# Decay factors of half 0 over three PSUM banks, later copies of z, and another split of the y sums in an eight-core Trainium2 kernel

## The diff under test

Rounds 2 to 15 take their decays in turn in banks 3, 6 and 7 (rounds 0 and 1 keep 6 and 7, half 1 keeps 7 and 6), and a decay waits for the scan that last read its bank. The four copies of z of half 1 go behind the decays n = 2 to 5, not behind n = 0 to 3. In half 0, block 3 is pooled in states 3, 7, 11, 15 instead of in all eight odd states; the other four are summed. In half 1, block 3 of states 9, 11, 13, 15 was added on VectorE and is summed now, so its separate join at the end falls away and the sum begins in PSUM with y's first term. C of half 1 is turned behind the fourth W_dt product instead of behind the first.

```diff
--- before.py
+++ after.py
@@ -100,8 +100,18 @@
 
 
     ROUNDS, HROUNDS, UPAIRS, BRING, SCALED = NH * S, 3, 4, 3, 6
-    A_BANKS, TURN_BANKS, SUM_BANKS = (6, 7), (4, 5), ({1: 0, 2: 1, 3: 2}, {1: 3, 3: 2})
+    A_BANKS, TURN_BANKS, SUM_BANKS = ((6, 7), (3, 6, 7), (7, 6)), (4, 5), ({1: 0, 2: 1, 3: 2}, {1: 3, 3: 2})
     YT_BANKS, OUT_BANKS, DOWN0_BANKS = ((0, 0), (0, 1)), ((1, 1), (6, 7)), (4, 5)
+
+    def decay_bank(n):
+
+        m = n - 2 * DTL
+        return A_BANKS[0][n % 2] if m < 0 else A_BANKS[2][n % 2] if n >= S * DTL else A_BANKS[1][m % 3]
+
+    def decay_bank_read(n):
+
+        before = [m for m in range(n) if decay_bank(m) == decay_bank(n)]
+        return before[-1] + 1 if before else 0
 
     def way(q, j):
 
@@ -109,16 +119,14 @@
         if j == 0:
             return "added"
         if h == 0:
-            return "pooled" if j == 3 and state % 2 else "summed"
-        if j == 3 and state >= S // 2 and state % 2:
-            return "added"
+            return "pooled" if j == 3 and state % 4 == 3 else "summed"
         return "pooled" if j == 2 else "summed"
 
     TURNS = (0, 1, 3, 2)
     ORDER = [(q, j) for q in range(ROUNDS) for j in TURNS]
     ADDED, SUMMED, POOLED = ([qj for qj in ORDER if way(*qj) == name] for name in ("added", "summed", "pooled"))
     TO_SCALE = [qj for qj in ORDER if way(*qj) != "added"]
-    MIXED = ((0, 3), (1, 3))
+    MIXED = ((0, 3),)
     TILE_ORDER = (0, 1, 3, 2, 4, 5, 6, 7)
     AT_BENT = (29.0, 29.5, 30.0, 30.5)
     AT_YG = (17.5, 18.2, 18.9)
@@ -1075,13 +1083,13 @@
                 h, s = divmod(q, S)
                 for d in range(DTL):
                     n = q * DTL + d
-                    if n >= 2:
-                        wait(h_ready, n - 1)
+                    if decay_bank_read(n):
+                        wait(h_ready, decay_bank_read(n))
                     if s == 0:
                         wait(dt_ready[h], d + 1)
-                    a_ready.step(A(whole(A_BANKS[n % 2]), dt_t[:, d, half_cols(h)], ACT.Exp, scale=a_neg[:, s:s + 1]))
-                    if q == 0:
-                        keep_z(TH + d)
+                    a_ready.step(A(whole(decay_bank(n)), dt_t[:, d, half_cols(h)], ACT.Exp, scale=a_neg[:, s:s + 1]))
+                    if 2 <= n < 2 + TH:
+                        keep_z(TH + n - 2)
                     if d == 0 and q >= 2:
                         scale_states(q - 2, 2)
                     if d >= 2 and q:
@@ -1489,7 +1497,7 @@
                 if h == 0:
                     wait(z_ready, i + 1)
                 if (h, j) in MIXED:
-                    wait(y_joined, h + 1)
+                    wait(y_joined, 1)
                 elif way(end, j) == "summed":
                     wait(y_summed, SUMMED.index((end, j)) + 1)
                 elif way(end, j) == "pooled":
@@ -1526,14 +1534,12 @@
                     if q == 2:
                         wait(d_psum[1], TH)
                     first = carry[:, s, d:d + 1] if h else 0.0
-                    h_ready.step(V.tensor_tensor_scan(h_r[q % HROUNDS][:, d], whole(A_BANKS[n % 2]),
+                    h_ready.step(V.tensor_tensor_scan(h_r[q % HROUNDS][:, d], whole(decay_bank(n)),
                                                       u_r[n // 2 % UPAIRS][:, d % 2], first, ALU.mult, ALU.add))
                     if q and d == 1:
                         add_y(q - 1, 0)
                         if q == S:
                             gate(0)
-                    if q and d == 2 and (q - 1, 3) in ADDED:
-                        add_y(q - 1, 3)
                     advance(parts, q + (d + 1) / DTL)
             advance(parts, DONE - 1)
 
@@ -1541,7 +1547,6 @@
             add_y(ROUNDS - 1, 0)
             gate(TH)
             bend_z(TH + 1)
-            add_y(ROUNDS - 1, 3)
             for k in range(TH + 1, NT + 2):
                 if k < NT:
                     gate(k)
@@ -1877,7 +1882,7 @@
                         wait(dt_ready[h], d - 1)
                     dt_psum[h].step(mm(whole(FRONT[h][d % 2]), w_dt[:, d * P:(d + 1) * P], x_rows[0:R, cols],
                                        start=True, stop=True))
-                    if d == 0:
+                    if d == (DTL - 1 if h else 0):
                         for i in range(TH):
                             at = (h * TH + i) * P
                             last = tr(PS[:, C_BANKS[h], i * 2 * S:(i + 1) * 2 * S], x_rows[R:XR, at:at + P],
@@ -1972,13 +1977,10 @@
                 y_summed.step(mm(whole(bank), ident[:, :], scaled_t[m % SCALED], start=(s == 0 and (h, j) in MIXED),
                                  stop=(s == S - 1 and (h, j) not in MIXED)))
 
-            def join(h):
-
-                if h:
-                    wait(y_added, len(ADDED))
-                else:
-                    wait(y_pooled, POOLED.index((S - 1, 3)) + 1)
-                y_joined.step(mm(whole(SUM_BANKS[h][3]), ident[:, :], y_s[:, h * TH + 3], start=False, stop=True))
+            def join():
+
+                wait(y_pooled, POOLED.index((S - 1, 3)) + 1)
+                y_joined.step(mm(whole(SUM_BANKS[0][3]), ident[:, :], y_s[:, 3], start=False, stop=True))
 
             def turned_used(q, j):
 
@@ -2089,15 +2091,13 @@
                     if q and n:
                         sum_states(q - 1, j)
                     if q == S and n == 3:
-                        join(0)
+                        join()
                     advance(parts, q + 1 + (n + 1) / TH)
             for j in TURNS:
                 sum_states(ROUNDS - 1, j)
             advance(parts, DONE - 1)
 
             for k in range(TH, NT + 1):
-                if k == NT - 1:
-                    join(1)
                 if k < NT:
                     turn_gated(k)
                 if k > TH:
```

## The program it belongs to

```python
dt = jax.nn.softplus(dt_r @ W_dt.T + b_dt)
a_diag = -jnp.exp(A_log)
def step(h, inp):
    dt_t, b_t, c_t, x_t = inp
    a_bar = jnp.exp(dt_t[:, :, None] * a_diag)
    h = a_bar * h + (dt_t * x_t)[:, :, None] * b_t[:, None, :]
    y = jnp.einsum('bds,bs->bd', h, c_t) + D * x_t
    return (h, y)
...
return y * jax.nn.silu(z) @ W_out.T
```

## Baseline

| What | Value |
|---|---|
| median of 3 runs | 588.89 us (588.75 to 589.3) |
| the profiled execution, its own time | 583.39 us |
| its span (slowest core, 7) | 581.4 us |
| spans of the 8 cores | 577.2 to 581.4 us |
| PE, DVE, ACT, POOL busy | 88%, 69%, 55%, 52% |
| first scan starts, last scan ends (core 7) | 329.01, 518.1 us |
| one scan tile on DVE, half 0 / half 1 (mean) | 1202 / 1268 ns |
| one decay on ACT (mean) | 688 ns |
| one "pooled" add on POOL (mean) | 1273 ns |
| one pair u on POOL (mean) | 2363 ns |

### Its profile

The page is one execution under the profiler, slowest core; times in us unless marked ns, Lnnn a source line. Parts: engine busy times, 40 slices in busy tenths (PEclk is TensorE's granted clock), DMA queues, the critical chain, the costliest instruction groups (busy, mean ns, idle before and its releaser), DMA issues. The chain is left out here.

```text
span 581.4 us, 9764 instructions; the slowest of 8 cores (577.2 to 581.4 us)
## 1 busy us (share of the span) xinstructions
PE 510.7 (88%) x3814; PEld 327.1 (56%) x3814; DVE 402.7 (69%) x655; ACT 318.4 (55%) x465; POOL 299.6 (52%) x245
## 2 busy tenths in 40 slices
PE   2999898999989999898998969888889788888997
PEld 2945865555555777565443445444546545447746
DVE  2436667999989612546847589999998999994101
ACT  1312112443434777764656668888876788865230
POOL 1000060999999301011124179999998999941100
PEclk9999779999999999999999979999999999999999
DMA  7964575500000000000010211111111111000011
GB/s 199 269 216 126 153 238 186 152 3 3 2 3 1 6 2 2 2 1 1 1 39 0 56 37 37 54 47 46 56 41 51 37 36 37 20 0 1 0 37 36
DMA packets 22195, 32.47 MB, mean 56 GB/s; under 512 B 4515, under 2 KB 13219, under 8 KB 22147
## 3 DMA queue, kind: packets, MB, share of 16 engines
q1 hardware_dynamic: 20918, 30.73, 18.2%
q10 hardware_dynamic: 1232, 1.12, 0.6%
HBM read 24.25 MB, written 1.21 MB: 44 GB/s over the span
## 5 line engine op out<-in xcount | busy, mean ns | idle before, releaser
L1019 ACT ACTIVATE arena<-PS 128x1024 f32<-128x1024 f32 x72 | 73.6, 1024 | 68.8 <-PE PS L1737 52.1
L833 POOL TENSOR_TENSOR arena<-arena 128x1024 f32<-128x1024 f32 x44 | 103.4, 2363 | 14.9 <-DVE arena L1429 14.5
L1301 DVE TENSOR_REDUCE slots<-PS 128x1 f32<-128x512 f32 (+3 forms) x152 | 93.0, 658 | 17.4 <-PE PS L1727 15.6
L2086 PEld LDWEIGHTS PS<-ident,arena 128*128 128x128 f32 x512 | 58.3, 143 | 79.2 <-DVE arena L1529 30.6
L2086 PE MATMUL PS<-ident,arena 128*128 128x128 f32 x512 | 74.2, 280 | 27.5 <-ACT z_first L1038 17.9
L1082 ACT ACTIVATE PS<-arena,a_neg 128x512 f32<-128x512 f32 x128 | 87.7, 688 | 13.1 <-DVE arena L1529 11.5
L1529 DVE TENSOR_TENSOR_SCAN arena<-PS,carry,arena 128x512 f32<-128x512 f32 x64 | 78.6, 1267 | 5.1 <-ACT PS L1082 4.9
L1529 DVE TENSOR_TENSOR_SCAN arena<-PS,arena 128x512 f32<-128x512 f32 x64 | 73.7, 1202 | 5.9 <-ACT PS L1082 5.8
L1724 PE MATMUL PS<-arena 96*128 96x512 bf16 (+3 forms) x192 | 58.4, 341 | 5.9 <-DVE slots L1301 2.0
L1737 PE MATMUL PS<-arena 99*128 99x128 bf16 x576 | 55.4, 219 | 0.0
L833 POOL TENSOR_TENSOR arena<-arena,cos 128x1024 f32<-128x1024 f32 x20 | 47.2, 2362 | 12.4 <-DVE arena L1529 12.4
(11 more groups left out here) (243 smaller groups left out, 918.7 us busy)
## 6 DMA issues: line engine op xcount, KB each, us to landing
arena<-b_d SPq DMA_DIRECT2D x22, 256.0 KB, 3.2
arena<-arena SPq DMA_DIRECT2D x22, 192.0 KB
cos<-b_d SPq DMA_DIRECT2D x10, 256.0 KB, 3.4
arena<-arena SPq DMA_DIRECT2D x22, 64.0 KB
z_first<-in_x SPq DMA_DIRECT2D x2, 512.0 KB, 8.7
arena<-in_WqT SPq DMA_DIRECT2D x1, 1024.0 KB, 12.2
arena<-in_WkT SPq DMA_DIRECT2D x1, 1024.0 KB, 15.4
w_in<-in_WvT SPq DMA_DIRECT2D x1, 1024.0 KB, 16.0
```

Of the source, the lines that this page charges most:

```text
L833: u_ready.step(pool.tensor_tensor(u_r[u % UPAIRS], dtx[:, 2 * p:2 * p + 2, half_cols(h)], bb[q % BRING].unsqueeze(1).broadcast_to([P, 2, H ...
L1019: ins = A(pT[g % P_RING], PS[:, 2 * (g % 2):2 * (g % 2) + 2, :].rearrange("p a n -> p (a n)"), ACT.Exp, scale=SCALE)
L1301: smax_read.step(V.tensor_reduce(slots[:, h * NT + q:(h + heads - 1) * NT + q + 1:NT, a // HALF:a // HALF + 1], parts, AX_X, ALU.max))
L2086: last = tr(PS[:, TURN_BANKS[j % 2], d * P:(d + 1) * P], h_r[q % HROUNDS][:, d, j * P:(j + 1) * P], ident[:, :])
```

## Measured

The edit saved 0.68% of the run time.

The changed kernel takes 585.62 us (median of 15 runs) beside 588.85 us of the kernel before in the same rounds. The ratio is 0.9932 with a 95% interval of 0.9907 to 0.9958, which is 5.5 to 2.5 us less, 4.0 us in the middle. The two medians are of all executions, while the ratio leaves out those in which the cores of one die ran at a lower clock, so it isn't their quotient.

The account below looks back on a forecast made before the run. VectorE, holding the 128 scans, was taken to bound from first to last scan, TensorE the chain behind; 2.4 + 0.5 + 0.6 + 1.5 + 0.7 = 5.7 us less gives 583.2 us, 8 times in 10 between 580.0 and 586.6.

Parts of the forecast that it names:

- C turned behind the W_dt products: Before the last softplus: moving the C turns from between the W_dt products brings the first scan forward by about 0.5 us.
- Later copies of z: At the start: 3.0 us idle before tiles 1 to 4 goes, two copies cost about 0.5 us later; 2.4 us counted.
- the term for the clock: At the 2.85 us idle at 350.06 us: TensorE's shorter gaps may keep its clock up; 0.6 us counted.
- The third bank: Half 0: VectorE bounds and a third bank does not reorder ScalarE's queue, so it gives nothing itself.
- The wait before round 3: Idle 2.85 us at 350.06 us, a decay behind a scaling awaiting TensorE's turns; stays unless TensorE's clock keeps up.
- Fewer adds on GpSimd in half 0: Rest of half 0: four fewer adds (1.27 us each) only keep GpSimd from falling behind; no gain counted.
- Late half 1: VectorE loses four adds and waits, nearly 4 us; TensorE and ScalarE each take four operations more; 1.5 us gain counted.
- way to the other side: Sums delay turns, scalings, decays 1.8 us in four odd states: 7.2 us, ending 591.9; slower by over 0.2%: 0.05.
- The end: Behind the scan: join and gate, 0.87 and 0.70 us, leave the chain, one 0.86 us sum enters; 0.7 us gain.

## Looking back

### Why the prediction was right in its direction and wrong in late half 1

The time was forecast at 583.2 us, 5.7 us less, between 580.0 and 586.6. The median was 585.62 us, and by the ratio the change is 4.0 us (2.5 to 5.5); the traces of all cores show 2.8 us of it. The main cause of the gain is the start of the scan: with the copies of z behind decays 2 to 5 the first five scans follow one another, and the stage from the first scan to the first of half 1 fell from 86.88 to 84.81 us. With these copies moved alone it fell by 1.2 us on cores with equal stretches of half clock. The end gave 2.3 us and the C turns 0.56, and block 3 of late half 1, moved from VectorE to ScalarE and TensorE, took 1.94 us back. Some 2.5 us of the gain come from shorter or missing stretches of half clock (TensorE granted 1.2 GHz instead of 2.4), about 1.25 us at the start and 1.3 us at the end. The work itself gives 0.56 + 0.8 + 1.0 - 1.94, about 0.4 us.

- **C turned behind the W_dt products (forecast 0.5 us).** The time from the copy of the x rows to the first scan went from 7.83 to 7.27 us on every core: 0.56 us. Right.
- **Later copies of z (forecast 2.4 us, and 0.6 us for the clock).** The idle times went away as forecast, and round 1 begins 3.4 us earlier (4.48 instead of 7.86 us after the first scan). The size is off at what comes after. The earlier scans run up against ScalarE's decays, which stand behind copies and scalings that wait for TensorE: round 1 takes 6.05 instead of 5.14 us, with idle times of 0.46 and 0.27 us in it that weren't there before. At the same 7 us of half clock round 2 takes 8.27 instead of 7.0 us, since the wait before round 3 grew from 1.64 to 1.95 us on seven cores to 2.96. So 1.2 us of what was won before tiles 1 to 4 is waited for again there. With equal stretches of half clock 0.8 us are left of the whole change in this stage and 1.2 us of the copies alone. The rest of the 2.07 us is that most cores now have a half-clock stretch of 3 to 4 us there where all had 7 us: the term for the clock was 0.6 us, and it measured about 1.25.
- **The third bank (forecast 0).** Right. With two banks again the stage stayed the same to 0.25 us.
- **The wait before round 3 (forecast to stay unless TensorE kept its clock up).** Right in kind: a decay stands there behind a scaling that waits for TensorE's turns, and the wait goes by the clock. In the changed kernel it is 2.96 us on the cores with 7 us of half clock, 1.7 us with 3 to 4 us, and none to speak of (0.04 us) without. The 2.85 us from which the forecast started were those of one core; on the other seven of that kernel it was 1.64 to 1.95 us. The first row is core 1 of the kernel before, the second core 6 of the changed one, where the last two scans of round 2 and the first two of round 3 follow one another:

```profile
346.80 2.52 DVE L1529 TENSOR_TENSOR_SCAN arena<-PS,arena 128x512 f32<-128x512 f32 x2 [1.71 <-ACT PS L1082]
```

```profile
346.73 4.88 DVE L1537 TENSOR_TENSOR_SCAN arena<-PS,arena 128x512 f32<-128x512 f32 x4
```

- **Fewer adds on GpSimd in half 0 (forecast 0).** Right from round 5 on: VectorE takes 5.12 us for each of rounds 5 to 15 in both kernels, and what GpSimd won is margin, 4.4 us instead of 2.3 between the end of an input pair and its scan at round 16. But round 4 takes 5.60 us instead of 5.21, and with two banks again it still did. With the copies of z alone moved it took 5.22. So the additional sums on TensorE, which were given no price, most likely cost 0.4 us there.
- **Late half 1 (forecast 1.5 us less).** This is the step that failed, sign and all: 1.94 us more. I took VectorE's four adds and their waits, nearly 4 us, as time won and took 2.5 us off for what the other engines get to do. Only three of the adds stand between the scans: in rounds 26 to 31 VectorE's busy time fell by 1.74 us (34.90 to 33.16), and its idle time rose by 3.70 us (2.31 to 6.01), as it waits for decays. With the scaling in the add's place ScalarE's queue sets the pace: the scaling waits for TensorE's turn and holds up the first decay of the next round, so that from decay to decay it is 3.24 us instead of 1.7. With block 3 added on VectorE again, the stage was 101.22 us as before. With all operations kept and only that scaling put behind the decay, it was 101.74. With three of the four sums nearly free on TensorE it was still 102.56, with three scalings nearly free on ScalarE 102.33. The forecast had late decays behind scalings as its way to the other side, but through the time of the sums on TensorE, which counts for only 0.6 us, and its price of 7.2 us was nearly four times too high.
- **The end (forecast 0.7 us less).** The work came out near the forecast, 1.0 us: join, gate and their gaps out, one sum in; without the join's removal the end took 63.24 us instead of 62.23. Another 1.3 us was not forecast. In the profiled executions, before, six of the eight cores ran at half clock for some 3 to 4 us about 188 us after the first scan, right at the last turns; after, none did. On those cores the end took 64.55 to 64.75 us, on the other two 63.24.

The clock of that last stretch shows in windows of core 0, first before and then after the change. The columns are from:to, length, busy us (x instructions) of PE, PEld, DVE, ACT and POOL, then the granted clock (PEclk), DMA share and GB/s.

```profile
510.00:515.00 5.00, 2.89 (x15) 1.89 (x14) 5.00 (x5) 3.38 (x6) 1.26 (x1) 0.89 0.00 0
515.00:520.00 5.00, 5.00 (x20) 2.78 (x19) 3.07 (x5) 1.31 (x2) 0.00 (x0) 0.76 0.00 0
```

```profile
510.00:515.00 5.00, 3.93 (x20) 2.21 (x20) 4.28 (x5) 4.84 (x9) 1.28 (x1) 1.00 0.00 0
515.00:520.00 5.00, 4.08 (x25) 2.53 (x23) 3.83 (x6) 2.17 (x4) 1.72 (x1) 1.00 0.00 0
```

And in the chain that ended last, of the same core, before and after:

```profile
513.95 1.97 PE PS L2086 x8
515.92 1.64 PE PS L1972 x2
```

```profile
516.26 1.09 PE PS L2088 x8
517.35 0.86 PE PS L1977 x2
```

Eight turns take 1.97 us at 1.2 GHz and 1.09 at 2.4, a sum 1.64 (nearly all of it at 1.2 GHz) and 0.86. What made the clock fall isn't settled. With block 3 added on VectorE again, but the rest changed, only one of eight cores had the stretch, and with the copies of z alone moved two had it; so the moved sums are not needed to lose it. That less time is spent at half clock is not peculiar to the profiled executions: over the cores with a mean granted clock above 0.95, the median clock is 0.976 in 13 executions of the kernel before and 0.982 in 10 of the changed one, and the median span of a core 579.7 and 577.6 us.

So the total came out inside the range with a step of the wrong sign in it: the loss of 1.94 us where 1.5 us of gain stood was partly covered by 1.3 us of clock at the end, on which nothing in the forecast counted. That part is luck.

### What to carry to other kernels

An add taken from the engine that runs the scans brought nothing here, as what replaced it entered the in-order queue that feeds that engine, ahead of its next delivery. In the late rounds this cost 1.94 us, and putting it behind the delivery gave 1.4 us back. Before such a move, read in the timeline what the feeding engine does between two of its deliveries, and put the new operation behind the delivery, not ahead of it. A third buffer did not help where the producer is late behind another instruction of its own queue. And compare such kernels stage by stage on all cores from a common event: here the stages agree to some 0.3 us among cores with equal clock, while whole runs differ by several us for reasons ahead of the change. A gain that comes from a shorter stretch of half clock is to be told apart from one in the work.

### What the runs showed of the hardware that I had not expected

The length of a half-clock stretch decides more of a stage than the change does. From the first scan to round 16 the changed kernel takes 86.05 us with 7 us of half clock, 84.8 with 3 to 4 us and 83.13 without, on cores of one execution that run the same program. The whole change is worth 0.8 us there at equal clock. The windows of core 4 (with 7 us of it), then of core 6 (without), with the columns of the windows above (PEclk is the third from the end):

```profile
338.00:343.00 5.00, 3.33 (x20) 2.10 (x18) 4.54 (x5) 4.24 (x8) 4.41 (x2) 1.00 0.15 52
343.00:346.00 3.00, 1.99 (x9) 2.02 (x10) 2.73 (x4) 2.06 (x4) 2.65 (x3) 0.52 0.00 0
```

```profile
338.00:343.00 5.00, 3.79 (x21) 2.31 (x19) 4.54 (x5) 4.09 (x7) 4.78 (x4) 1.00 0.15 43
343.00:346.00 3.00, 1.53 (x10) 1.32 (x11) 2.73 (x3) 2.89 (x6) 2.54 (x3) 1.00 0.05 16
```

The same eight turns of TensorE in this place, behind the same idle time of 1.68 us, first core 4, then core 6:

```profile
344.01 1.94 PE L2088 MATMUL PS<-ident,arena 128*128 128x128 f32 x8 [1.68 <-ACT z_first L1046]
```

```profile
344.47 1.06 PE L2088 MATMUL PS<-ident,arena 128*128 128x128 f32 x8 [1.68 <-ACT z_first L1046]
```

Both cores have gaps on TensorE here (3.33 and 3.79 busy of 5 us), and one falls to 1.2 GHz where the other stays at 2.4. The Trainium skill ("TensorE: Matmul & The Clock Gate", section "HAM oscillation — how this bites in real kernels") says that waits between groups of matmuls let the array fall back to the half rate. The trace agrees that the fall comes at such gaps, and shows beside it that the same gaps don't always bring it.
